# A long convolution on one core: column tiles of the product, the inverse transform and the statistics laid out anew

## The chip, the cores and the metric

The kernel runs on one core of one Trainium2 chip. A core has a matrix engine (TensorE, PE in the rows; its weight loads are PEld), a vector engine (VectorE, DVE), an activation engine (ScalarE, ACT), a general engine (GpSimd, POOL), a queue engine that issues transfers (SyncE, SP), and 16 DMA engines that carry them between HBM and the on-chip memory of 128 partitions. The metric is the device time of the whole program in microseconds; lower is better. Everything is float32.

## The reference: what must be computed

The input `x` is 64 images of 192 channels of 56x56. Layer 0 normalises `x` over 32 groups of six channels, convolves every channel with a 55x55 filter of its own (made by a small sine network from positions, times a decay), and adds. Layer 1 normalises the result, applies a factorised axial attention and adds again. Cut to what matters for the change:

```python
k = einsum('bchw,oc->bohw', sin(f2 * (W2 h + b2)), W3) * (exp(-distance_map * abs(deltas)) + shift)
xf = rfft2(gn(x), s); kf = rfft2(k, s)
y = irfft2(xf * kf, s)[..., 27:83, 27:83] + bias * gn(x)
x = x + y                        # layer 0
x = x + attention(gn(x), ...)    # layer 1: needs sums of x and of x*x over each group and image
```

`gn` takes mean and variance over the six channels of a group and the 56x56 pixels, per image.

## The kernel before, in words

The program has three stages: `filters` (makes the filters and stores their transform over one axis in HBM, `khat`), `convolution`, and `attention`. The change touches `convolution` and a few lines of `filters`; `attention` stays.

**Convolution works one channel per step, 192 steps.** A step's data is the channel in all 64 images. It lies as 112 partitions (56 rows of the image times two halves `p` of the batch) by 32 images x 56 columns. Over image rows the convolution is done by a transform of 42 frequencies, over columns as a Toeplitz product in each frequency:

- A, `forward` (L490, written out by `forward_out` on ACT L588 and, for units 0, 1 and 2, half of it on DVE L697): transforms the rows into `xhat`.
- B, `toeplitz` (L507, written out with the group's scale by ACT L603): for each of 42 frequencies a product of 120 x 64 (64 images) with 112 columns. Two frequencies stand beside each other in the array, at output columns 0 to 63 and 64 to 127.
- T, `turn` (DVE L707): a 32x32-blockwise transpose of the products, 128 x 2688 in two instructions.
- D, `inverse` (L520, added to `x` by `inverse_out`, DVE L719): four units of two accumulating products 128 x 112 x 448.
- R and S, `sums` and `square_sums` (DVE L725, L731): sums of the new `x` and of its squares over image columns; the squares are made by ACT (L611, Q).
- N, `bn` (DVE L638): 32 statistics instructions per group of six channels, for the next group, spread over steps 2 to 4 of a group; then V, Y, W, M, S the short chain that makes mean and scale.
- POOL makes the lower half of the Toeplitz operand from the upper half that was loaded (L467, L470).

**What sets the order.** Each engine's order in a step is written by hand in the tables `PE_STEP`, `ACT_STEP`, `DVE_STEP` and their variants for the fifth (`MEAN`) and sixth (`LAST`) step of a group. A step of the table handles channel n's products, channel n+1's forward transform and channel n-1's inverse. The engines run in order and meet by semaphores. 14 laps of 12 steps run as a loop, the first and last 12 steps stand outside it.

**The queue of SP** carries nearly all transfers of this stage, in one order per step: load the Toeplitz operand of channel n+2 (two transfers, of 48 and 8 partitions, in pieces of 448 bytes), store the finished channel n-2 (`x1`, 112 partitions), store its sums (`rsum`, after waits for R and S), wait until the store of `x1` has landed, load into the freed place the channel twelve later. `x` has twelve places, the Toeplitz operand three.

## Time and profile before

| | us |
|---|---|
| median of three runs | 5530.67 (5510.74 to 5538.52) |
| the profiled execution | 5522.3 |
| its span, first to last instruction | 5520.1 |
| mean granted TensorE clock | 0.958 of full |

The profile's page gives each engine's busy time and share of the span; the busiest is not by that the one that sets the time. Views by stretches show how busy each engine and the DMA engines are in a stage; the timeline shows the instructions of one engine in order of time, with the idle time before them and who ended it. The convolution lies between about 140 and 3690 us of the span, attention behind it.

### The profile page before, as it was taken

To read this page: it belongs to the slowest core of one execution; us is meant where nothing else is said; L and a number is where in the kernel's file an instruction comes from. 1 tells how busy PE (TensorE), PEld (TensorE's weight loads), DVE (VectorE), ACT (ScalarE), POOL (GpSimd) and SP (SyncE) were. 2 spreads that over 40 slices of the span, in tenths; PEclk is the share of its full clock that TensorE was granted. 3 is DMA by queue.
4 is the path that set the end of the run, shared out by engine and by line. 5 is a ranking of instruction groups with operands and counts; after the bars stand their busy time and mean duration, and the time that the engine had idled before them with its cause. 6 is when DMAs were issued, how large, how long until landed. Compare 5 with 4: busy or idle time off the path is not lost. (4 is left out here: it accounts for less than half of the span.)

```text
span 5520.1 us, 129154 instructions
## 1 busy us (share of the span) xinstructions
PE 4808.7 (87%) x46030; PEld 3639.0 (66%) x46030; DVE 4234.7 (77%) x6017; ACT 3929.8 (71%) x11570; POOL 2425.8 (44%) x2162
## 2 busy tenths in 40 slices
PE   5799899889998898988988989968888888888887
PEld 2566566566665566656656666648888887887886
DVE  3588878887788788878887888875767777677777
ACT  3677677777777777767767777747777777777774
POOL 3333333333333333333333333326666666666664
PEclk7899999999999999999999999988999999999998
DMA  4688787888787888877878788758777777777775
GB/s 133 106 154 157 140 155 148 146 149 148 148 155 141 156 150 146 151 143 150 154 140 156 148 144 149 131 116 152 181 177 176 180 177 176 180 178 179 178 178 141
DMA packets 1278143, 850.99 MB, mean 154 GB/s; under 512 B 1207839, under 2 KB 1208729, under 8 KB 1276848
## 3 DMA queue, kind: packets, MB, share of 16 engines
q1 hardware_dynamic: 1277456, 841.77, 76.1%
q8 instruction: 439, 7.19, 0.6%
q14 instruction: 248, 2.03, 0.1%
HBM read 517.98 MB, written 320.95 MB: 152 GB/s over the span
## 5 line engine op out<-in xcount | busy, mean ns | idle before, releaser
L588 ACT ACTIVATE c_xhat<-c_pa 64x252 f32<-64x252 f32 (+1 forms) x3456 | 1388.1, 402 | 569.0 <-PE c_pa L490 538.9
L467 POOL TENSOR_TENSOR c_toep<-c_toep,c_minus 56x2352 f32<-56x2352 f32 x192 | 790.5, 4117 | 2272.9 <-DMA c_toep<-khat 2272.9
L520 PE MATMUL c_pd<-c_prodT,c_inv 128*112 128x448 f32 x3072 | 1386.0, 575 | 127.2 <-DVE c_prodT L707 127.2
L603 ACT ACTIVATE c_prod<-c_pb,c_scale_of 128x224 f32<-128x224 f32 (+1 forms) x2304 | 891.6, 447 | 394.4 <-PE c_pb L507 379.3
L490 PE MATMUL c_pa<-c_fwd,s_x 114*64 114x168 f32 x12288 | 1121.0, 314 | 29.4 <-DMA s_x<-c_below 26.6
L507 PEld LDWEIGHTS c_pb<-c_toep,c_xhat 120*64 120x64 f32 x16128 | 856.6, 138 | 414.0 <-issue 402.1
L507 PE MATMUL c_pb<-c_toep,c_xhat 120*64 120x112 f32 x16128 | 1004.8, 263 | 141.0 <-ACT c_xhat L588 108.7
L490 PEld LDWEIGHTS c_pa<-c_fwd,s_x 114*64 114x64 f32 x12288 | 823.8, 139 | 303.4 <-issue 274.2
L1075 PE MATMUL t_psum<-t_weights,t_xT 112*96 112x140 f32 x7168 | 1014.8, 287 | 1.5 <-ACT t_vfeat L1204 0.9
L520 PEld LDWEIGHTS c_pd<-c_prodT,c_inv 128*112 128x112 f32 x3072 | 492.9, 180 | 603.9 <-issue 548.2
L1075 PEld LDWEIGHTS t_psum<-t_weights,t_xT 112*96 112x96 f32 x7168 | 879.1, 166 | 7.0 <-issue 1.3
L719 DVE TENSOR_TENSOR s_x<-c_pd,s_x 112x448 f32<-112x448 f32 x768 | 478.1, 623 | 369.5 <-PE c_pd L520 356.8
L697 DVE COPY c_xhat<-c_pa 64x252 f32<-64x252 f32 x1152 | 558.0, 484 | 184.4 <-PE c_pa L490 166.9
L707 DVE STREAM_TRANSPOSE c_prodT<-c_prod 128x1344 f32<-128x1344 f32 x384 | 604.0, 1573 | 84.8 <-issue 60.2
L927 POOL TENSOR_SCALAR t_xn<-t_x,t_cols 96x448 f32<-96x448 f32 x896 | 645.4, 729 | 0.2 <-issue 0.2
L1175 ACT ACTIVATE t_junk<-t_pturn 112x192 f32<-112x192 f32 x1792 | 591.9, 354 | 0.0
L1067 PE MATMUL t_pturn<-t_eye,t_xn 96*112 96x96 f32 x3584 | 447.6, 258 | 154.5 <-DVE t_E L1367 63.1
L1168 ACT ACTIVATE t_xT<-t_pturn 112x384 f32<-112x384 f32 x896 | 455.9, 509 | 159.2 <-PE t_pturn L1067 152.0
L1067 PEld LDWEIGHTS t_pturn<-t_eye,t_xn 96*112 96x112 f32 x3584 | 368.6, 140 | 194.1 <-issue 107.0
L1312 DVE SCALAR_TENSOR_TENSOR t_x<-t_x,t_bias,t_pterm 96x1792 f32<-96x1792 f32 (+1 forms) x256 | 469.7, 1835 | 0.0
L470 POOL COPY c_toep<-c_toep 56x2352 f32<-56x2352 f32 x192 | 455.1, 2370 | 0.0
L1014 POOL TENSOR_TENSOR t_x<-t_x,t_columns 96x448 f32<-96x448 f32 x384 | 431.2, 1137 | 50.5 <-DVE t_columns L1375 50.4
(138 smaller groups left out, 4497.5 us busy)
## 6 DMA issues: line engine op xcount, KB each, us to landing
c_toep<-khat SPq DMA_DIRECT2D x192, 882.0 KB
s_x<-in_x SPq DMA_DIRECT2D x192, 784.0 KB, 6.0
x<-s_x SPq DMA_DIRECT2D x192, 784.0 KB, 11.0
t_x<-x SPq DMA_DIRECT2D x128, 672.0 KB, 5.5
out<-t_x SPq DMA_DIRECT2D x128, 672.0 KB, 5.5
t_x<-x SPq DMA_DIRECT2D x128, 504.0 KB, 4.5
out<-t_x SPq DMA_DIRECT2D x128, 504.0 KB, 5.3
c_toep<-khat SPq DMA_DIRECT2D x192, 147.0 KB
```

The source lines that it names most:

```text
L467: nc.gpsimd.tensor_tensor(lower[:, :, :, 0], upper[:, :, :, 1], minus[0:W].rearrange("p (u v) -> p u v", u=1).broadcast_to([W, U, W]), ALU ...
L490: mm = pe.matmul(pa[HALF * j:HALF * j + HALF, k % 2, 4 * U * r:4 * U * r + 4 * U], x[0:KX, s, c, b0:b0 + HALF], fwd[:], start=True, stop=True)
L507: mm = pe.matmul(pb[HALF * half:HALF * half + B, k % PB_BANKS, 2 * W * r:2 * W * r + 2 * W], xhat[0:KT, par, u, :], toep[0:KT, at, u].rear ...
L520: mm = pe.matmul(pd[0:KP, k % 2, 0:VP // 2 * HB], inv[:, 2 * vh + r, :], prodT[:, VP // 2 * part:VP // 2 * part + VP // 2, vh + r, :], sta ...
L588: ins = nc.scalar.activation(dst, src, ACT.Copy)
L603: ins = nc.scalar.activation(dst, src, ACT.Copy, scale=scale_of[:, s:s + 1])
L697: ins = nc.vector.tensor_copy(dst, src)
L707: nc.vector.transpose(prodT[:, rows].rearrange("p v k b -> p (v k b)"), prod[:, n % 2, rows].rearrange("p v l -> p (v l)")).then_inc(turne ...
L927: eng.tensor_scalar(xn[:, slot, m], x[:, k, m].rearrange("p h w -> p (h w)")[:, CPX * c:CPX * c + CPX], cols[:, k, 3, m:m + 1], cols[:, k, ...
L1067: mm = pe.transpose(pturn[0:PX, bank(j, u), C * r + HC * h:C * r + HC * h + HC], xn[:, slot, h, at:at + PX], eye[0:HC, 0:HC])
L1075: mm = pe.matmul(psum[0:HC, 0, at:at + TERMS], xT[:, j % 2, block, HC * h:HC * h + HC], by_block[:, block, :], start=(block + h == 0), sto ...
L1175: ins = nc.scalar.activation(junk[:, u % 2, r], pturn[0:PX, bank(j, u), C * r:C * r + C], ACT.Square, accum_out=n2[:, UB * u + r:UB * u + ...
```

## The change

- **Layout.** The two halves of the batch now lie at partitions 0 to 55 and 64 to 119 instead of 0 to 111. Every load and store of `x`, `x1` and `rsum` becomes two transfers of 56 partitions. The eight unused partitions are cleared once, in `filters`.
- **Products in four 32-column tiles.** B takes one half of the batch (32 images) at a time and puts four frequencies beside each other (11, 11, 10 and 10 of them; two products are repeated to fill up): 88 products of 120 x 32 x 112 a step instead of 42 of 120 x 64 x 112. ACT writes each unit out with one instruction of 448 or 336 columns instead of two of 224 or 168.
- **One inverse pass.** With all frequencies of a half in one column of blocks, D needs no accumulation: per unit two products 128 x 64 x 448 beside each other (one for each half) instead of two accumulating ones 128 x 112 x 448. The transposes grow from 2688 to 3584 columns a step, in four instructions.
- **Forward copies.** DVE takes a part of two forward units instead of three; ACT takes the rest.
- **Gathered squares.** POOL adds the squares of the six channels of a group (`gather`), and DVE reduces them once per group, not once per channel; the rows of the other channels in `rsum` are zeros.
- **Statistics apart.** The statistics of a group's channels one to three and four to six are taken by separate instructions (64 of half the size per group), over five steps instead of three, with a semaphore for each half's loads.
- **Queues.** SP loads the next channel ahead of the store of sums and waits for the squares of a channel, not for their sum; the sums go out a step later. The two small loads of `below` move from SP's queue to ACT's.

```diff
-UH = U // 2
-VP = W // 2
-PITCH = 96
+QUARTER = 32
+U_PER = [11, 11, 10, 10]
+U_FROM = [0, 11, 22, 32]
+UQ = max(U_PER)
+VD = W // 4
 A_UNITS = [3, 3, 3, 3, 2, 2]
-B_UNITS = [4, 4, 4, 3, 3, 3]
-DVE_A = (0, 1, 2)
+B_UNITS = [4, 4, 3]
+DVE_A = (0, 1)
...
-DVE_STEP = "T0 A0 T1 D0 A1 N0 D1 A2 R0 N1 S0 D2 N2 D3".split()
+DVE_STEP = "H0 H1 A0 A1 R0 D0 G0 N0 D1 N1 D2 N2 D3 G1 S0".split()
...
                 def load_x(slot, c, channel):
-                    sp.dma_start(x[0:KP, slot, c, 0:HB * W], d["x"][channel].rearrange("p h b w -> (p h) (b w)"))\
-                        .then_inc(x_in[slot], 16)
+                    for p in range(2):
+                        sp.dma_start(x[HALF * p:HALF * p + H, slot, c, 0:HB * W],
+                                     d["x"][channel, p].rearrange("h b w -> h (b w)")).then_inc(x_in[slot][c // CS], 16)
...
                     if live(it, n - 2):
-                        os, oc = divmod((n - 2) % CI, CG)
                         sp.wait_ge(d_add, (it * CI + n - 1) * ND)
-                        sp.dma_start(x1[channel - 2].rearrange("p h b w -> (p h) (b w)"), x[0:KP, os, oc, 0:HB * W])\
-                            .then_inc(stored[n % 2], 16)
-                    if c == 4 and live(it, n + 2):
-                        load_below(1 - s, it * 2 + n // CG + 2)
-                    if live(it, n - 2):
+                        for p in range(2):
+                            sp.dma_start(x1[channel - 2, p].rearrange("h b w -> h (b w)"),
+                                         x[HALF * p:HALF * p + H, os, oc, 0:HB * W]).then_inc(stored[p][n % 2], 16)
+                    if live(it, n - 2 + CI) and live(it, n - 2):
                         sp.wait_ge(summed, channel - 1)
-                        sp.wait_ge(sq_summed, channel - 1)
-                        sp.dma_start(rsum[channel - 2].rearrange("a p h b -> (p h) a b"), rs[:, os * CG + oc])\
-                            .then_inc(sums_out[n % 2], 16)
-                        if live(it, n - 2 + CI):
-                            sp.wait_ge(stored[n % 2], 16 * (it * (CI // 2) + (n - 2) // 2 + 1))
-                            wait(sp, sums_out[(n - 1) % 2], 16 * (it * (CI // 2) + (n - 3) // 2 + 1))
-                            load_x(os, oc, channel - 2 + CI)
+                        sp.wait_ge(squared, channel - 1)
+                        for p in range(2):
+                            sp.wait_ge(stored[p][n % 2], 16 * (it * (CI // 2) + (n - 2) // 2 + 1))
+                        load_x(os, oc, channel - 2 + CI)
+                    if live(it, n - 3):
+                        old = (n - 3) % CI
+                        if old % CG == CG - 1:
+                            sp.wait_ge(sq_summed, it * 2 + (n - 3) // CG + 1)
+                        else:
+                            sp.wait_ge(summed, channel - 2)
+                        for p in range(2):
+                            sp.dma_start(rsum[channel - 3, :, p].rearrange("a h b -> h a b"), rs[HALF * p:HALF * p + H, old])\
+                                .then_inc(sums_out[(n - 1) % 2], 16)
...
+                def gather(it, n):
...
+                    first = n % CG == 0
+                    if live(it, n + 3):
+                        pool.wait_ge(toep_made, 2 * (it * CI + n + 4))
+                    pool.wait_ge(squared, it * CI + n + 1)
+                    if first:
+                        wait(pool, sq_summed, it * 2 + n // CG)
+                        nc.gpsimd.tensor_tensor(energy[:], square[:], ones[:].rearrange("p (o w) -> p o w", o=1)
+                                                .broadcast_to([KP, HB, W]), ALU.mult).then_inc(gathered, 1)
+                    else:
+                        nc.gpsimd.tensor_tensor(energy[:], energy[:], square[:], ALU.add).then_inc(gathered, 1)
...
-                    for r in range(B_UNITS[k]):
-                        for half in range(2):
-                            u = UH * half + sum(B_UNITS[:k]) + r
-                            mm = pe.matmul(pb[HALF * half:HALF * half + B, k % PB_BANKS, 2 * W * r:2 * W * r + 2 * W],
-                                           xhat[0:KT, par, u, :], toep[0:KT, at, u].rearrange("p v r -> p (v r)"),
+                    p, t = divmod(k, len(B_UNITS))
+                    for r in range(B_UNITS[t]):
+                        for q in range(4):
+                            u = U_FROM[q] + min(sum(B_UNITS[:t]) + r, U_PER[q] - 1)
+                            mm = pe.matmul(pb[QUARTER * q:QUARTER * q + HB, k % PB_BANKS, 2 * W * r:2 * W * r + 2 * W],
+                                           xhat[0:KT, par, u, HB * p:HB * p + HB], toep[0:KT, at, u].rearrange("p v r -> p (v r)"),
                                            start=True, stop=True)
...
-                    for r in range(2):
-                        mm = pe.matmul(pd[0:KP, k % 2, 0:VP // 2 * HB], inv[:, 2 * vh + r, :],
-                                       prodT[:, VP // 2 * part:VP // 2 * part + VP // 2, vh + r, :],
-                                       start=(r == 0), stop=(r == 1))
+                    for p in range(2):
+                        mm = pe.matmul(pd[HALF * p:HALF * p + HALF, k % 2, 0:VD * HB], inv[:],
+                                       prodT[:, p, VD * k:VD * k + VD, :], start=True, stop=True)
```

**TensorE, one ordinary step.** `c_pb` are the products, `c_pa` the forward transform, `c_pd` the inverse. Before:

```order
L507 MATMUL c_pb<-c_toep,c_xhat 64x112 x8
L490 MATMUL c_pa<-c_fwd,s_x 64x168 x6
L507 MATMUL c_pb<-c_toep,c_xhat 64x112 x8
L520 MATMUL c_pd<-c_prodT,c_inv 112x448 x2
L490 MATMUL c_pa<-c_fwd,s_x 64x168 x6
```

and now, in the table's order:

```order
L538 MATMUL c_pb<-c_toep,c_xhat 32x112 x28
L520 MATMUL c_pa<-c_fwd,s_x 64x168 x12
L538 MATMUL c_pb<-c_toep,c_xhat 32x112 x16
L520 MATMUL c_pa<-c_fwd,s_x 64x168 x6
L538 MATMUL c_pb<-c_toep,c_xhat 32x112 x12
L550 MATMUL c_pd<-c_prodT,c_inv 64x448 x2
```

The products have become twice as many and half as wide, they run on from one step's last unit into the next one's first (12 and 16 are the 28), and the inverse's two products per unit fill 64 columns each, side by side.

**SP, one ordinary step.** `s_x` is the place of a channel on the chip, `in_x` the input, `x1` the stored result. Before:

```order
L405 ISA [waits c_b_mm]
L405 DMA c_toep<-khat 48x42x112
...
L405 DMA c_toep<-khat 8x42x112
...
L425 ISA [waits c_d_add]
L425 DMA x1<-s_x 112x1792
L432 ISA [waits c_sq_summed,c_summed]
L432 DMA rsum<-c_rs 112x2x32
L397 ISA [waits c_sums_out0,c_stored1]
L397 DMA s_x<-in_x 112x1792
```

and now:

```order
L430 ISA [waits c_d_add]
L430 DMA x1<-s_x 56x1792
L430 ISA
L430 DMA x1<-s_x 56x1792
L436 ISA [waits c_squared,c_summed]
L409 ISA [waits c_stored10,c_stored00]
L409 DMA s_x<-in_x 56x1792
...
L445 ISA [waits c_summed]
L445 DMA rsum<-c_rs 56x2x32
```

The wait for the sums of squares is gone from the way between store and load, the store of sums stands behind the load, and each large transfer has become two.

## Rows read from the trace of the kernel before

**Rows 1.** By stretches: length; PE, PEld, DVE, ACT, POOL; clock, DMA share, GB/s.
```profile
1000.00:2000.00 1000.00, 899.57 (x8926) 605.06 (x8924) 822.83 (x1168) 725.68 (x1698) 348.73 (x109) 0.98 0.81 149
2000.00:3000.00 1000.00, 904.45 (x8991) 608.73 (x8986) 827.87 (x1185) 729.83 (x1708) 350.27 (x109) 0.98 0.81 149
```

**Rows 2.** SP's timeline: start, us, line, transfer; second and 184th channel's store.
```profile
222.24 2.01 SPq L425 DMA_DIRECT2D x<-s_x  x1
...
3560.53 1.77 SPq L425 DMA_DIRECT2D x<-s_x  x1
```

**Rows 3.** SP's timeline, one turn in an ordinary step.
```profile
2030.11 0.35 SPq L397 DMA_DIRECT2D s_x<-in_x  x1
2030.72 4.20 SPq L405 DMA_DIRECT2D c_toep<-khat  x2
2035.17 1.59 SPq L425 DMA_DIRECT2D x<-s_x  x1
2046.00 0.34 SPq L432 DMA_DIRECT2D rsum<-c_rs  x1
2046.67 0.35 SPq L397 DMA_DIRECT2D s_x<-in_x  x1
```

**Rows 4.** By stretches of 1 us, within that turn.
```profile
2030.00:2031.00 1.00, 1.00 (x4) 0.35 (x2) 0.00 (x0) 0.99 (x4) 1.00 (x1) 1.00 0.19 29
2032.00:2033.00 1.00, 1.00 (x20) 1.00 (x22) 1.00 (x2) 0.00 (x0) 1.00 (x2) 1.00 0.94 315
2038.00:2039.00 1.00, 1.00 (x5) 0.60 (x4) 0.33 (x1) 0.97 (x3) 0.00 (x0) 1.00 1.15 130
```

**Rows 5.** Waits of SP from 1000 to 3000 us: us in total, times, longest.
```profile
SPq L431 <- DVE c_rs L731: 886.9, 93, 15.4
SPq L412 <- ACT c_below L574: 190.0, 19, 11.9
```

**Rows 6.** By stretches: loads of 112 partitions alone, then of 96 partitions.
```profile
20.00:30.00 10.00, 3.10 (x8) 0.61 (x8) 9.41 (x21) 1.57 (x3) 0.00 (x0) 1.00 1.02 310
3697.00:3719.00 22.00, 4.76 (x24) 4.64 (x22) 16.03 (x7) 0.60 (x3) 0.00 (x0) 0.50 1.01 238
```

**Rows 7.** Groups, 1000 to 3000 us: count; busy us, mean ns; idle before.
```profile
L520 PE MATMUL c_pd<-c_prodT,c_inv 128*112 128x448 f32 x1741 | 785.8, 575 | 79.9 <-DVE c_prodT L707 79.9
L588 ACT ACTIVATE c_xhat<-c_pa 64x252 f32<-64x252 f32 (+1 forms) x1954 | 785.0, 402 | 320.5 <-PE c_pa L490 303.0
L603 ACT ACTIVATE c_prod<-c_pb,c_scale_of 128x168 f32<-128x168 f32 (+1 forms) x1304 | 504.7, 447 | 220.9 <-PE c_pb L507 211.8 <-DVE c_prodT L707 1.2
L467 POOL TENSOR_TENSOR c_toep<-c_toep,c_minus 56x2352 f32<-56x2352 f32 x109 | 448.8, 4118 | 1301.0 <-DMA c_toep<-khat 1301.0
L707 DVE STREAM_TRANSPOSE c_prodT<-c_prod 128x1344 f32<-128x1344 f32 x218 | 343.0, 1573 | 54.8 <-issue 38.0 <-ACT c_prod L603 13.4
L697 DVE COPY c_xhat<-c_pa 64x252 f32<-64x252 f32 x654 | 316.2, 483 | 85.1 <-PE c_pa L490 75.2
L638 DVE BATCH_NORM_STATS2 s_stats<-s_x 112x6 f32<-112x336 f32 x582 | 251.6, 495 | 1.7
L731 DVE TENSOR_REDUCE c_rs<-c_square 112x32 f32<-112x1792 f32 x109 | 218.8, 2007 | 0.0
```

**Rows 8.** Groups of the whole run: products now, and the form with 32 columns.
```profile
L507 PE MATMUL c_pb<-c_toep,c_xhat 120*64 120x112 f32 x16128 | 1004.8, 263 | 141.0 <-ACT c_xhat L588 108.7 <-issue 19.0 <-POOL c_toep L470 7.5
L1135 PE MATMUL t_chain<-t_ET_fsq,t_V 68*32 68x56 f32 x1024 | 27.6, 220 | 5.7 <-ACT t_ET_fsq L1234 1.0
```

**Rows 9.** SP's timeline in the last lap, where no `x` is loaded.
```profile
3607.91 0.33 SPq L432 DMA_DIRECT2D rsum<-c_rs  x1
...
3624.48 0.33 SPq L432 DMA_DIRECT2D rsum<-c_rs  x1
```

**Rows 10.** Timelines of DVE and PE where a lap begins: idle before, in brackets.
```profile
2143.73 1.58 DVE L707 STREAM_TRANSPOSE c_prodT<-c_prod 128x1344 f32<-128x1344 f32 x1 [5.47 <-issue]
...
2145.45 3.32 PE L520 MATMUL c_pd<-c_prodT,c_inv 128*112 128x448 f32 x4 [3.97 <-DVE c_prodT L707]
```

259 lines of the change are left out of this document (142 added, 117 removed).

## The prediction, written before the result was known

> **What bounds the kernel now.** I read the stretches first. In the convolution no engine is full: PE is busy 90% of the time, DVE 82%, ACT 73%, POOL 35%, and the DMA engines 81% [rows 1]. The stage is a pipeline with one channel per step; from the second store of a finished channel to the 184th it takes (3560.53 - 222.24) / 182 = 18.34 us a step [rows 2]. So two rings are to be looked for, one of computing and one of transfers, and the waits between them.
>
> The ring of transfers is in SP's timeline [rows 3]: load of `x` at 2030.11, the Toeplitz operand, the store, and once that has landed the next load at 2046.67. That is 16.56 us. The DMA engines are full for all of it but about two microseconds around the load's issue: share 0.19 at 2030, 0.94 at 2032, over 1 at 2038 [rows 4]. The ring of computing has the same length by chance: in the last lap, where no `x` is loaded and no statistics are made, a step takes 3624.48 - 3607.91 = 16.57 us [rows 9]. The other 1.8 us of the mean step come from where the rings hold each other: SP waits 886.9 us in 2000 for the sums of squares before it may load, and 190.0 us for `below` [rows 5]; DVE carries 32 statistics instructions in three of six steps; and each lap of 12 steps begins with a stall of DVE of 5.47 us, after which PE runs at half clock: four inverse matmuls take 3.32 us [rows 10]. With 109 steps in 2000 us, DVE has 15.1 us of work a step, PE 16.6, ACT 13.4, POOL 6.4 [rows 1].
>
> **The change, part by part, in us per step.**
>
> PE, inverse. 16 instructions take 785.8 / 109 = 7.2 [rows 7]. Half the passes at the same 448 columns side by side: -3.6, and at least -3.0 if the switch between tile shapes stays. PE, products: 84 instructions of 64 columns take 1004.8 / 192 = 5.2, that is 125 ns for a pair beside each other [rows 8]. The form with 32 columns exists in attention: 27 ns for each instruction, 108 for four, with 56 streamed columns [rows 8]. So four tiles do run together there. 44 groups of four at the 125 ns of today's pair are 5.5: +0.3. If four were no faster than one after the other (62 ns each) it would be 176 x 0.062 = 11.0: +5.7. I take +0.3, as the nearest row shows the tiles side by side. PE: 16.6 - 3.3 = about 13.3.
>
> DVE: transposes 3584 columns at 1573 / 1344 ns are 4.2 for 3.15, +1.05; one forward unit less, -2 x 0.48 = -0.97; squares' sums once in six, -2.01 x 5 / 6 = -1.67 [rows 7]. Statistics: 10.7 instructions of half size for 5.3 of 251.6 / 582 = 0.43; between 0.22 and 0.43 each, so 0 to +2.3; I take 0.26, as such instructions grow with their columns: +0.5. The wider chain of the mean: +0.3. Sum -0.8, DVE 14.3 (16.1 with the upper end). They are also spread, so that no step holds more than 16 of them. ACT: four instructions for two in a forward unit, +0.9; six of double width for twelve of 0.39, at least -0.9 by the small parts that go and at most -2.3, taken -1.3 [rows 7]: 13.0. POOL: one addition of 1792 columns, 4.12 x 1792 / 2352 = +3.1 [rows 7], hidden: POOL has 12 idle microseconds a step. It stands in POOL's queue behind the making of a Toeplitz operand, whose next one waits for a load anyway (1301.0 us in 2000).
>
> Computing would thus turn in about 15 (DVE's work and its waits), 20 in the mean step, and the lap's stall adds 0.5: 16.3 on average against 18.34. All that is worth something only if the transfers follow.
>
> The queue. Gone from SP's way to the load are the wait for the sums of squares, which need DVE late in a step (now the squares of ACT, mid-step), and `below`. So the transfer ring can run at its own length. With three Toeplitz places and twelve of `x`, a step's computing can lag the transfers by more than ten microseconds before SP has to wait; I cost the lap's stall and the mean step at nothing under this cover. Without the cover they are about 1.3 a step again.
>
> But the ring itself grows. 112 rows of 7168 bytes are 7 for each of 16 engines: at 310 GB/s [rows 6], 2.59 us, or 0.37 a row. 56 rows cannot be dealt evenly; some engine carries 4 of each half, 8 in all. Lower end: one row more, +0.37, for the load and the same for the store. Upper end: the loads of 96 partitions, also unevenly laid, move only 238 GB/s with all engines busy [rows 6], 14.9 per engine; 8 rows at that rate take 3.85: +1.26 each. I take the upper end for the load, where all engines start together on the same half, and the lower for the store, which engines reach at different times. Ring: 16.56 + 1.26 + 0.37 = 18.2. The six small issues more (0.6 each) stand behind the load, while its data flows: nothing; uncovered, at most +1.2.
>
> On that dealing, the trace has the 48 and 8 partitions of the Toeplitz load in two transfers [rows 3], which costs an issue more. The Trainium skill, "DMA: Bandwidth & Descriptors", section on why a DMA increments its semaphore by 16, says that a transfer uses the largest number of engines up to 16 that divides its outer dimension; by that estimate 56 rows use 14 engines with 4 rows each and two stand idle, which is the same 8 rows. No row here shows a transfer of 56.
>
> Sum: 182 steps of 18.2 for 18.34, -26. The last seven steps, without loads, are bound by computing: 15.2 for 16.5, -9. The start: clears of the spare partitions lie in the idle beginning of POOL, +1. From the profiled execution's 5522 us (its span is 5520, and the median of the runs 5531) that is 5488, rounded for what SP's unevenness may give: **5485 us**, 0.8% under the median. Half a per cent, 28 us, is about what a measurement of this kernel can tell from no change: within it is 5503 to 5558.
>
> **The rivals.**
>
> *The transfer ring grows by one row only.* For it: the single rate of 315 GB/s in a load of the kernel [rows 4] shows no penalty for how rows lie. Against: 238 GB/s for 96 partitions. Ring 16.56 + 0.74 = 17.3: 182 x -1.04 - 8 = -197, 5325 us. Chance 0.22.
>
> *Slower: engines meet on the same partitions, in both directions.* Of the upper half only the lower partitions are written, then only the others, so that engines crowd on few ways in; in the store too. The price is the upper end twice: 16.56 + 2.52 = 19.1, 182 x +0.74 - 8 = +127, 5650 us. It decides from a ring of 18.4 on. For it: 238 against 310; against, in the store: engines with fewer Toeplitz pieces get there 2 us earlier. Chance 0.18. The Trainium skill, "SBUF — State Buffer", section on the DMA port swizzle, states that partitions 32 apart share a port and that bandwidth goes by the ports reached; 56 partitions reach 8 of 16. By its 27 GB/s a port two engines would get 13.6 each, and 8 rows 4.2 us, an estimate from that page beyond my upper end; in both directions its ring would be 20.1 and the time 5835 us. The lower rate of 96 partitions in rows 6 agrees with its direction.
>
> *Four narrow tiles do not run together* with 120 rows and 112 columns: PE 13.3 + 5.4 = 18.7 and its waits of 1 to 2, over 20 a step: 5522 + 182 x 1.8 = 5850 us. For it only that the row in attention has fewer rows and columns. Chance 0.06.
>
> *The change gives what it means to:* the transfers hold nothing, and computing sets 16.3: -2.0 x 182 = 5155 us. Against: the ring of 16.56 is already full of data. Chance 0.04.
>
> **How the numbers follow.** The forecast's own case (ring 17.8 to 18.6, 5415 to 5560 us) has 0.50: 0.34 of it faster, 0.13 within half a per cent, 0.03 slower. With the rivals: faster 0.34 + 0.22 + 0.04 = 0.60; same 0.13 + 0.02 (the milder end of the second rival) = 0.15; slower 0.03 + 0.16 + 0.06 = 0.25. The range reaches down to the first rival and up to near the second: 5310 to 5640.
>
> **What would show it.** Right: the SP timeline turns evenly in 18.2 us, the share of the DMA engines stays near 0.8 or falls by two idle engines, PE falls under 80% with its idle time before the products ended by POOL's Toeplitz operand, and the wait of SP before the load is for its own store, not for DVE or ACT. The inverse's busy time halves, the products' stays near 1000 us. Wrong: SP waiting for the squares or for `d_add`; a ring of 17.3 or 19.1; a products' row of 60 ns for each instruction; transposes or statistics with means far over 1.1 and 0.3 us.

## The result, and the profile after

The changed kernel takes 5586.23 us, median of four runs (5580.82 to 5604.07), against 5520.70 (5509.42 to 5538.52): a ratio of 1.0135, 95% interval 1.0114 to 1.0157. It is slower by 1.35%. The forecast was 5485 us, faster; the time lies inside the range of 5310 to 5640 us, the sign is wrong. Ratios here and below are of the fast runs of both kernels; only in e8 are there others, two of its ten runs (6280 and 13862 us), and its median of 5538 counts them.

Where the time went, in the profiled executions (5602.3 us of span against 5520.1). From the second store of a channel to the 184th, SP's timeline of after:

```profile
225.25 2.54 SPq L430 DMA_DIRECT2D x<-s_x  x2
...
3638.88 2.38 SPq L430 DMA_DIRECT2D x<-s_x  x2
```

(3638.88 - 225.25) / 182 = 18.76 us a step, for 18.34 before [rows 2]: +75 us. The last eight steps, which load no `x`, take 109.7 us for 123.8: -14. The rest is at the edges: +3 to the second store, +5 behind the last, where the sum of squares now waits for POOL, and 13 in the attention stage, which the change does not touch and which took as long as before in the profile of f3 below (1829 us); that part is the variation of one execution.

The stage by windows (core's engines: busy us and instructions; then granted clock, share of the DMA engines, GB/s), after:

```profile
core 0: us, PE busy (x) PEld busy (x) DVE busy (x) ACT busy (x) POOL busy (x), PEclk, DMA share, GB/s
1000.00:2000.00 1000.00, 795.04 (x13552) 542.78 (x13548) 730.52 (x1393) 732.53 (x1442) 548.73 (x160) 0.89 0.84 145
2000.00:3000.00 1000.00, 798.06 (x13764) 547.67 (x13766) 731.75 (x1408) 742.32 (x1463) 548.58 (x160) 0.90 0.84 146
```

Against [rows 1] PE and DVE have become lighter: 15.0 and 13.8 us a step (18704 products, 176 a step, are 106.3 steps in 2000 us) for 16.6 and 15.1. But the DMA engines are busier, 0.84 for 0.81, while they move less, 145 for 149 GB/s. That pair of columns is the line to stop at: the same bytes cost more engine time. SP's waits from 1000 to 3000 us say that it matters:

```profile
SPq L436 <- DMA x<-s_x: 947.3, 159, 11.3
SPq L434 <- ACT c_square L650: 56.0, 24, 8.6
```

SP now waits for its own store and hardly for an engine, where before it waited for DVE and for `below` [rows 5]. The ring of transfers turns without slack. One ordinary turn, against [rows 3]:

```profile
2007.36 0.91 SPq L409 DMA_DIRECT2D s_x<-in_x  x2
2008.45 0.89 SPq L445 DMA_DIRECT2D rsum<-c_rs  x2
2009.61 3.73 SPq L417 DMA_DIRECT2D c_toep<-khat  x2
2013.58 2.33 SPq L430 DMA_DIRECT2D x<-s_x  x2
2025.72 0.87 SPq L409 DMA_DIRECT2D s_x<-in_x  x2
```

18.36 us from load to load, for 16.56 there. One turn in twelve, where the loop over the laps begins again, is another:

```profile
2191.19 0.87 SPq L409 DMA_DIRECT2D s_x<-in_x  x2
2192.24 0.89 SPq L445 DMA_DIRECT2D rsum<-c_rs  x2
2198.22 2.25 SPq L417 DMA_DIRECT2D c_toep<-khat  x2
2200.77 2.35 SPq L430 DMA_DIRECT2D x<-s_x  x2
2213.59 0.87 SPq L409 DMA_DIRECT2D s_x<-in_x  x2
```

It takes 22.40 us, because SP issues nothing from 2193.13 to 2198.22 and waits for nothing there: its record has the loop's branch, which ends at 2193.30, and the next instruction at 2197.95. Before, the Toeplitz load follows at once in the same place:

```profile
2136.26 1.03 SPq L397 DMA_DIRECT2D s_x<-in_x  x1
2137.96 4.30 SPq L405 DMA_DIRECT2D c_toep<-khat  x2
```

There it was DVE that stopped [rows 10]. Now the computing engines stop as well, for longer: DVE's idle time in which it waits for nothing was 38.0 us in 2000 before (its L707), now it is 69.9 (L750, below), and PE's before its products 4.6, now 119.8 (L538, below).

And the groups that the forecast had priced, 1000 to 3000 us (count, busy us, mean ns, idle before):

```profile
L538 PE MATMUL c_pb<-c_toep,c_xhat 120*32 120x112 f32 x18704 | 635.5, 276 | 204.7 <-issue 119.8 <-ACT c_xhat L627 46.4 <-POOL c_toep L481 23.6
...
L750 DVE STREAM_TRANSPOSE c_prodT<-c_prod 128x896 f32<-128x896 f32 x426 | 459.3, 1101 | 182.8 <-PE c_pd L550 85.5 <-issue 69.9 <-ACT c_prod L643 27.3
...
L550 PE MATMUL c_pd<-c_prodT,c_inv 128*64 128x448 f32 x1696 | 432.8, 589 | 80.5 <-DVE s_x L761 80.4
L496 POOL TENSOR_TENSOR c_energy<-c_energy,c_square 120x1792 f32<-120x1792 f32 x89 | 357.1, 4013 | 280.8 <-ACT c_square L650 278.2 <-POOL c_toep L481 1.1
```

### The profile page after: what moved, and what is told of

Read it like the earlier page. It is cut to its first block and busy times, and to the rows that moved or that the text cites. A ratio compares the mean times of both kernels' runs of the same rounds, so it can differ in the third digit from the quotient of the medians.

```text
span 5602.3 us, 168130 instructions
## 1 busy us (share of the span) xinstructions
PE 4489.2 (80%) x63758; PEld 3461.7 (62%) x63758; DVE 3975.3 (71%) x6945; ACT 4030.9 (72%) x10802; POOL 3198.7 (57%) x2357
## 3 DMA queue, kind: packets, MB, share of 16 engines
q10 hardware_dynamic: 768, 2.75, 0.4%
## 5 line engine op out<-in xcount | busy, mean ns | idle before, releaser
L538 PE MATMUL c_pb<-c_toep,c_xhat 120*32 120x112 f32 x33792 | 1136.7, 275 | 335.3 <-issue 189.0
L520 PE MATMUL c_pa<-c_fwd,s_x 122*64 122x168 f32 x12288 | 1164.9, 330 | 194.9 <-DVE c_xhat L741 163.5
L538 PEld LDWEIGHTS c_pb<-c_toep,c_xhat 120*32 120x32 f32 x33792 | 844.2, 115 | 718.2 <-issue 652.3
L520 PEld LDWEIGHTS c_pa<-c_fwd,s_x 122*64 122x64 f32 x12288 | 909.7, 147 | 591.0 <-issue 349.6
L478 POOL TENSOR_TENSOR c_toep<-c_toep,c_minus 56x2352 f32<-56x2352 f32 x192 | 790.8, 4119 | 794.3 <-DMA c_toep<-khat 790.0
L643 ACT ACTIVATE c_prod<-c_pb,c_scale_of 128x448 f32<-128x448 f32 (+1 forms) x1152 | 746.1, 668 | 504.5 <-PE c_pb L538 420.7
L750 DVE STREAM_TRANSPOSE c_prodT<-c_prod 128x896 f32<-128x896 f32 x768 | 827.7, 1101 | 314.8 <-PE c_pd L550 156.7
L496 POOL TENSOR_TENSOR c_energy<-c_energy,c_square 120x1792 f32<-120x1792 f32 x160 | 641.9, 4012 | 525.9 <-ACT c_square L650 521.3
L550 PE MATMUL c_pd<-c_prodT,c_inv 128*64 128x448 f32 x3072 | 783.6, 589 | 156.8 <-DVE s_x L761 154.7
L761 DVE TENSOR_TENSOR s_x<-c_pd,s_x 120x448 f32<-120x448 f32 x768 | 472.6, 616 | 296.6 <-PE c_pd L550 293.4
L679 DVE BATCH_NORM_STATS2 s_stats<-s_x 120x6 f32<-120x168 f32 x1984 | 499.8, 323 | 198.9 <-DMA s_x<-in_x 198.9
```

Of the source, the lines that this page charges most:

```text
L478: nc.gpsimd.tensor_tensor(lower[:, :, :, 0], upper[:, :, :, 1], minus[0:W].rearrange("p (u v) -> p u v", u=1).broadcast_to([W, U, W]), ALU ...
L496: nc.gpsimd.tensor_tensor(energy[:], energy[:], square[:], ALU.add).then_inc(gathered, 1)
L520: mm = pe.matmul(pa[HALF * j:HALF * j + HALF, k % 2, 4 * U * r:4 * U * r + 4 * U], x[0:KX, s, c, b0:b0 + HALF], fwd[:], start=True, stop=True)
L538: mm = pe.matmul(pb[QUARTER * q:QUARTER * q + HB, k % PB_BANKS, 2 * W * r:2 * W * r + 2 * W], xhat[0:KT, par, u, HB * p:HB * p + HB], toep ...
L550: mm = pe.matmul(pd[HALF * p:HALF * p + HALF, k % 2, 0:VD * HB], inv[:], prodT[:, p, VD * k:VD * k + VD, :], start=True, stop=True)
L643: nc.scalar.activation(dst, src, ACT.Copy, scale=scale_of[:, s, p:p + 1]).then_inc(b_out, 1)
```

## The experiments

A table of the ring of transfers goes with all of them. It is read from the trace's records of issues and landings between 1000 and 3000 us; each number is a median in us. "Slack" is the time from the store's landing to the next load's issue. The last column is the mean time of a 448-byte packet of the Toeplitz load, in ns.

| kernel | load, issue to landing | Toeplitz lands behind it | store lands behind that | ring | slack | packet |
|---|---|---|---|---|---|---|
| before | 5.95 | 8.68 | 1.74 | 16.42 | 1.65 | 61 |
| e1, before with the transfers split | 6.49 | 8.76 | 1.98 | 17.20 | 0.30 | 58 |
| e8, before with the tile moved | 5.87 | 9.66 | 1.69 | 17.25 | 0.17 | 68 |
| e11, before with both | 6.45 | 9.67 | 2.00 | 18.08 | 0.20 | 65 |
| after | 6.36 | 9.76 | 2.08 | 18.21 | 0.23 | 64 |
| e5, after with the tile moved back | 6.30 | 8.87 | 2.07 | 17.32 | 0.23 | 57 |

Medians do not show SP's stop behind the branch of a lap. In the 13 laps of the loop its median is 4.6 us in after, 4.7 in e5, 5.9 in e1 and 5.8 in e11; it is 0.24 us in before, e4 and e8, the kernels that load and store `x` in one transfer each. Where the split loads are cut to a row (e3, e9) it is 2.5.

### Which side sets the time: e1 to e4

Theory: the longer ring of transfers made the kernel slow, by its 56-row transfers. Rival: the computing side.

**e1**, the kernel before with split transfers:

```diff
-sp.dma_start(x[0:KP, slot, c, ...], d["x"][channel]...).then_inc(x_in[slot], 16)
+for p in range(2):
+    sp.dma_start(x[H * p:H * p + H, slot, c, ...], d["x"][channel, p]...).then_inc(x_in[slot], 16)
```

and the same for the store.

> The kernel before with one edit: the load of x and the store of x1 each go as two transfers of 56 partitions, as in the changed kernel, though into partitions 0 to 111. Theory (the longer ring of transfers made the changed kernel slow, and its length comes from the 56-row transfers): the ring of 16.56 us grows by one to three rows of 0.37 to 0.4 us, 0.4 to 1.2, and since the ring already shares the mean step of 18.34 us with other waits, the step grows by 0.3 to 1.0 us: 5575 to 5700 us, 5620 as the middle. Rival (the split costs nothing, the growth is the computing side of the change): within 0.5% of before, 5500 to 5550.

Measured: 5545.26 us, ratio 1.0050 (1.0030 to 1.0069). The ring grew by 0.78 us, 0.5 in the load and 0.2 in the store, and the slack took nearly all of it. That is 0.5% of the 1.35% that were to be explained; the time lies in the rival's range and under the theory's.

**e2**, the changed kernel with loads of 48 rows for 56 in each half:

```diff
-sp.dma_start(x[HALF * p:HALF * p + H, slot, c, ...], d["x"][channel, p]...)
+sp.dma_start(x[HALF * p:HALF * p + 48, slot, c, ...], d["x"][channel, p, 0:48]...)
```

> The changed kernel, but each half of x is loaded in rows 0 to 47 only (the other 8 of 56 rows are left out, the store is whole). 48 rows can be dealt evenly over 16 engines, three each, where 56 give some engine four. Theory (the ring of transfers of about 18.6 us sets the step): the fullest engines save two of their 8 rows, 2 x 0.4 us = -0.8 us a step, 182 steps: 5440 us. Rival (computing sets the step): 5570 to 5590.

Measured: 5641.16 us, 1.0210 (1.0187 to 1.0232). Fewer bytes, and slower than after. Neither theory allowed that. The packets of the Toeplitz load had grown to 68 ns: something other than the amount of `x` decided.

**e3 and e4**, both kernels with one row per load of `x`.

> The changed kernel, but each transfer of x's load in the convolution's steps brings one row instead of 56 (the rest of x is left out). This shows what computing would set with the transfers out of the way. Theory (my forecast's computing ring, 15 us in an ordinary step, 16.3 on average): 5586 - 182 x (18.65 - 16.3) = 5160 us. Rival (the computing side has grown as well, by waits that the forecast did not count): 17.5 us a step or more, 5375 us or more.

> The kernel before, with x's load in the convolution's steps cut to one row of one half. Its computing ring is 16.57 us in the last lap, with statistics and the mean step added 17.0 to 17.6. Theory (before was held by both rings together, 1.8 us of the step from their mutual waits): 17.3 us a step, 5521 - 182 x 1.04 = 5330 us. Rival (before is bound by computing alone): above 5480. The difference to the run without loads of the changed kernel is what the change gives computing: 1.0 us a step by the theory, 180 us.

Measured: e3 5390.01 us (0.9753, 0.9736 to 0.9770), e4 5542.11 (1.0040, 1.0024 to 1.0056). The second is the more instructive. Without a load to speak of, its ring is 13.55 us, and the kernel is no faster. SP's waits in e4:

```profile
SPq L431 <- DVE c_rs L731: 1189.9, 108, 19.6
SPq L412 <- ACT c_below L574: 243.8, 18, 14.5
```

What the ring gave up went into the wait for DVE (886.9 before [rows 5]). So **the kernel before was set by computing alone**, and the 18.34 us were no meeting of two rings: the transfers lay inside with 1.65 us to spare. In e3 SP still waited for its own store in most steps (880.2 us in 2000), so computing was not seen alone there; e9 comes nearer to that.

### The place of the Toeplitz tile: e5 to e8

The packets pointed to the operand itself. Its load is the same instruction in both kernels, but the tile is not where it was. The change made `stats` twice as large and `mean` 120 columns wide instead of 112; with that the tile moved from byte 113344 of a partition, a multiple of 64, to byte 114144, which is 32 past one.

**e5** moves it by 32 bytes; **e8** does the same to the kernel before, whose tile thereby leaves its multiple of 64:

```diff
 "mean": sb("mean", [KP, KP]),
+"pad": sb("pad", [KP, 8]),
```

> The changed kernel with 32 bytes of each partition left free behind the matrix of the mean. The change made two tiles ahead of the Toeplitz operand larger, so that it now begins at byte 114144 of a partition, which is no multiple of 64; before it began at 113344, which is one. Here it begins at 114176, a multiple of 64 again. The 448-byte packets that fill it take 64 ns on average in the changed kernel (66 without loads of x), 58 to 61 before. Theory A (the place of the tile makes its packets slow): the mean goes back to 58 to 61, 168 packets on the fullest engine times 5 ns = -0.9 us a turn of 18.8: 5420 us. Theory B (the packets are slow for another reason, contention): no change, 5575 to 5600.

> The kernel before with 32 bytes left free at the same place, so that its Toeplitz tile begins at a byte that is no multiple of 64. Theory A (the place matters): mean of the 448-byte packets up from 61 to 65 ns, ring of transfers from 16.4 to 17.4 us; as SP has 1.65 us of slack behind it (median), the kernel is slower by little: 5525 to 5580. Theory B: packets and time unchanged, 5510 to 5535.

Measured: e5 5489.48 us, 0.9941 (0.9923 to 0.9959); e8 5538.40, 1.0008 (0.9984 to 1.0032). Eight unused floats turn the sign of the whole change: 97 us. Theory A had put e5 at 5420: the ring did become 0.9 us shorter, but the mean step only 0.63 (18.76 to 18.13 us between the same stores as above), so the ring was not all that held the step. The queue of the transfers from 1000 to 3000 us (packets, MB, share of 16 engines), in after and in e5:

```profile
q1 hardware_dynamic: 308368, 285.24, 81.9%
```

```profile
q1 hardware_dynamic: 320246, 296.44, 79.4%
```

and in before and in e8:

```profile
q1 hardware_dynamic: 313228, 294.46, 80.2%
```

```profile
q1 hardware_dynamic: 311166, 292.21, 85.8%
```

Share x 16 x 2000 us over the packets is 85 ns for one in after and 79 in e5, 82 in before and 88 in e8. In the Toeplitz packets alone it is 64 against 57 ns and 61 against 68, and in the table the leg of the Toeplitz load is 0.9 to 1.0 us longer wherever the tile lies badly. The kernel before has slack for that and loses nothing; after has none.

Why 32 bytes matter, no run here shows. The Trainium skill, "DMA: Bandwidth & Descriptors", section on how a descriptor splits into AXI transactions, has a rule that fits: transactions begin at multiples of 256 bytes, and a descriptor that begins elsewhere needs more of them. Counted over the 126 pieces of the three tiles, a piece of 448 bytes touches 2.51 such blocks at 113344, 2.75 at 114144 and 2.50 at 114176: an estimate of +10%, where the packets show +12%. The page speaks of reads, and these are the places that are written, so it is an agreement in size only. Nor does the size tell which block counts: in blocks of 64 bytes the same pieces touch 7 at both good places and 8 at both bad ones, an estimate of +14% from the addresses.

**e6** issues the sums' stores ahead of the wait for the store, in five of six steps; **e7** has both edits.

```diff
 # after the store of x1, before the waits of the load
+if live(it, n - 3) and old % CG != CG - 1:
+    sp.wait_ge(summed, channel - 2)
+    sums_store()
```

> The changed kernel, but SP issues the two stores of row sums behind the store of x1, ahead of its wait for that store, in five of six steps (in the sixth, where squares' sums are waited for, they stay behind the load). In the changed kernel they stand between the load of x and the Toeplitz load: they land 6.2 us after their issue, behind the load's data, and put off the Toeplitz load's issue by 1.1 us. Before, they went out ahead of the load and landed in 1.55 us. Theory A (their packets of 128 bytes, 16 on an engine, cost the full queue 0.7 to 1.1 us a turn): 5586 - 184 x 5/6 x 0.9 = 5450 us. Theory B (they are hidden behind the load's data): 5575 to 5600.

> Both edits at once: the Toeplitz tile at a multiple of 64 bytes, the row sums issued early. If both costs are real the ring of transfers falls by 1.8 us from 18.8 to about 17.0, and the computing ring, which gave 5390 us in the run without loads of x, takes over at about the same length: 5370 to 5420 us, 5395 as the middle, faster than before by 2%. If neither is real: 5580.

Measured: e6 5623.37 us (1.0178, 1.0161 to 1.0195), e7 5479.64 (0.9919, 0.9895 to 0.9943). The theory on the sums fell: alone the edit is slower than after by 0.4%, and beside the aligned tile it changes 0.2%, less than the intervals. e7 was put at 5395 if both costs were real and at 5580 if neither was; only the tile's was. The ring of e6 is 18.48 us against 18.21, with the load landing no earlier (6.41). SP's stop at the lap is a microsecond longer there (5.65 us); why the rest is worse stays open.

### Both effects in the kernel before, and what computing allows: e9 to e12

> The kernel before with the two transfer effects of the change together, and none of its computing: x's load and store in two transfers of 56 partitions, and the Toeplitz tile at a byte that is no multiple of 64. One alone made the ring of transfers 0.8 us longer (time +0.5%), the other 0.8 to 1.0 (time +0.1%), each swallowed by the 1.65 us that SP has to spare. Theory: together they use the slack up; ring 16.4 + 0.8 + 1.0 = 18.2 in the median step, time 5580 to 5640 us, at least as slow as the changed kernel, which then owes nothing of its slowness to computing. Rival (the changed kernel's ring has a third part, of its own order of issues, of about 1 us): 5545 to 5570.

Measured for **e11** (the edits of e1 and e8 together): 5607.40 us, 1.0155 (1.0119 to 1.0190). This is the run that settles where the loss comes from. The kernel before, with all of its old computing and none of the new, becomes as slow as the changed kernel once it has the new transfers. Alone they cost 0.5% and 0.1%, together 1.55%: the first took the slack that hid the second. The split brings SP's stop at the lap with it, in e1 and here (5.8 us), so the three runs do not price that stop by itself.

> The changed kernel with the Toeplitz tile at a multiple of 64 bytes and x loaded in rows 0 to 47 of each half only. The same loads in the changed kernel as it is gave 5641 us, 55 more than whole loads, with 68 ns for a 448-byte packet against 64. Theory A (this came of the tile's place: with all 16 engines filled evenly more of them write the badly placed tile at a time): here the shorter loads save 0 to 0.8 us a turn, 5340 to 5490 us. Theory B (48 rows are worse by themselves, by how they lie): 5540 us, again 55 more than with whole loads.

Measured for **e10**: 5504.63 us, 0.9944 (0.9926 to 0.9962), the same as e5 with whole loads, and in the range of neither theory. The loss of time in e2 is not there beside the well placed tile, but its signs are: the Toeplitz packets take 61 ns for 57 (68 for 64 in e2), and the ring is 0.3 us longer (17.59 for 17.32; 18.51 for 18.21 in e2). The hoped-for gain of even loads is absent: the rows that some engines carry beyond others cost nothing that this kernel shows.

**e9** is e7 without loads of `x`.

> The kernel of both edits (Toeplitz tile at a multiple of 64 bytes, row sums issued early), with the loads of x in the convolution's steps cut to one row of each half. In the run without loads of the changed kernel SP still waited for its own store in most steps (turn 17.2 us, of which the Toeplitz load 12.3), so it did not show computing alone. Here that ring is 1 to 2 us shorter. Theory (computing sets 16.3 us a step, as forecast): 5479 - 184 x (18.1 - 16.3) = 5150 us. Rival (computing itself takes about 17): 5280 to 5330.

Measured: 5375.60 us, 0.9719 (0.9689 to 0.9749), more than both theories had. Between the same stores a step takes 17.58 us. SP waits for the squares (527.6 us in 2000) more than for its own store (428.6), so computing sets most steps here, not all. SP's timeline in e9, four stores:

```profile
2102.55 2.41 SPq L430 DMA_DIRECT2D x<-s_x  x2
...
2127.28 2.47 SPq L430 DMA_DIRECT2D x<-s_x  x2
...
2142.90 2.18 SPq L430 DMA_DIRECT2D x<-s_x  x2
...
2168.19 2.35 SPq L430 DMA_DIRECT2D x<-s_x  x2
```

They are 24.7, 15.6 and 25.3 us apart, and the next ones 14.6, 15.1, 14.2 and 17.5. The ordinary step is the 15 us of the forecast. The steps around the mean and the head of a lap are 20 to 25, and no other step makes up for them. In 2000 us PE is idle for 97.8 us while it waits for nothing that the profile shows, 0.9 us a step; before it was 4.6 us in all.

**e12** loads `x` one step later, into a place whose store was issued a step before; the statistics that would come too early move to later steps.

```diff
-if live(it, n - 2 + CI) and live(it, n - 2): ... load_x(os, oc, channel - 2 + CI)
+if live(it, n - 3 + CI) and live(it, n - 3):
+    for p in range(2): sp.wait_ge(stored[p][(n - 1) % 2], ...)
+    sp.wait_ge(summed, channel - 2); sp.wait_ge(squared, channel - 2)
+    load_x(ls, lc, channel - 3 + CI)
```

> The changed kernel with the Toeplitz tile at a multiple of 64 bytes, and the load of x one step later: SP loads into the place whose store it issued a step ago, and so need not wait for the store that it has just issued. For that the statistics of the next group's channels four to six move from steps 2 to 4 into steps 3 and 4 (10 of them more in the step of the mean, +2.5 us there). Theory (the turn is a chain of latencies, load, Toeplitz, store, landing, and not the engines' work): the chain is gone, computing sets the step at 16.3 to 17.0 us, plus 0.3: 5200 to 5330 us. Rival (the engines' own work, 15.0 us a step on average and more on the fullest, sets 17.5 or more): 5430 to 5490.

Measured: 5481.74 us, 0.9921 (0.9894 to 0.9948). The wait for the own store is gone, and SP waits for PE and DVE instead (669.4 and 220.7 us); a step takes 18.04 us against 18.13 in e5. The chain of latencies was not what was left: behind it stands computing with its heavy steps, 21.8 and 20.5 us on average where the mean is made and 25.3 where a lap begins.

### What holds computing: f1 to f6

In e5, DVE's timeline in the step of the mean, and POOL's over the same stretch:

```profile
2192.13 4.02 DVE L688 TENSOR_TENSOR c_part<-s_stats 120x64 f32<-120x64 f32 x1
2196.07 2.32 DVE L689 TENSOR_TENSOR c_part<-s_stats 120x64 f32<-120x64 f32 x1
2198.30 0.26 DVE L690 TENSOR_TENSOR c_part<-s_stats 120x64 f32<-120x64 f32 x1
```

```profile
2186.20 4.02 POOL L496 TENSOR_TENSOR c_energy<-c_energy,c_square 120x1792 f32<-120x1792 f32 x1 [3.51 <-ACT c_square L650]
2191.92 4.10 POOL L478 TENSOR_TENSOR c_toep<-c_toep,c_minus 56x2352 f32<-56x2352 f32 x1 [1.70 <-DMA c_toep<-khat]
2195.97 2.29 POOL L481 COPY c_toep<-c_toep 56x2352 f32<-56x2352 f32 x1
```

Three DVE instructions of the same shape take 4.02, 2.32 and 0.26 us. The first ends as POOL's L478 ends, the second as L481 ends. That is the rule and no single case: of the chain's instructions that fill `c_part`, `c_q` and `c_mv` in e5, 30 take over 0.8 us, and each of the 30 runs beside one of POOL's two instructions on `c_toep` and ends within 0.3 us of it; of the 287 that run beside none, none does. I first blamed the gathering (L496), whose 4.0 us is the same length; f1 and f4 were made for that.

**f1** cuts the gathering to one of 32 images (left out of the sum); **f4** splits it into four instructions. Both on top of e7.

> The kernel of both edits (5480 us) with POOL's gathering of squares cut to one of 32 images of each place (the rest of the sum is left out), so that POOL's 4.0 us instruction becomes a short one. Small instructions of DVE in the chain of the mean take up to 4.1 us beside it (usually 0.2), and ACT and PE stand behind that chain for 5 us in one step of six. Theory A (the gathering holds DVE and through it the mean step, 3 us in six steps): -0.3 to -0.6 us a step, 5370 to 5430 us. Theory B (transfers hide it): 5465 to 5495.

> The kernel of both edits with the gathering in four instructions of 8 images. If DVE's small instructions wait for one POOL instruction to end, they wait 1 us instead of 4: the maximum of the chain's instructions falls from 4.1 to about 1.2 us. Theory A: -2 us in six steps, 5410 to 5460 us. Theory B: 5465 to 5500.

Measured: f1 5458.88 us (0.9896, 0.9865 to 0.9927), f4 5464.47 (0.9908, 0.9871 to 0.9944). Gains of 0.2% over e7, within the intervals, and the chain of the mean is unchanged: its instructions take 6.4 us together in e7, 6.6 in f1, 6.3 in f4, with single ones of 4.1 to 4.2 us in all three. The gathering is not what stops DVE: in none of these kernels does it run beside the chain. The making of the Toeplitz operand stops it, and only where the chain falls beside it. In after that is rare, 7 slow instructions for the 30 of e5, and the chain takes 4.2 us there: moving the tile back moved the chain against POOL's work. The Trainium skill, "SBUF — State Buffer", section on who interferes with whom, states the rule: DVE and GpSimd share one pair of ports, and a DVE instruction with two inputs in SBUF contends with a GpSimd instruction that reads SBUF. The two rows of 4.02 and 2.32 us agree with it.

**f2** (on e7) and **f3** (on e12) move the chain of the mean from the head of its step behind the transposes and forward units:

```diff
-PE_MEAN = "B0 A0 A1 M0 B1 A2 B2 D0 ..."
+PE_MEAN = "B0 A0 A1 B1 A2 B2 M0 D0 ..."
-ACT_MEAN = "B0 A0 A1 V0 B1 A2 B2 A3 ..."
+ACT_MEAN = "B0 A0 A1 B1 A2 B2 V0 A3 ..."
-DVE_MEAN = "N0 N1 H0 V0 H1 A0 A1 D0 ..."
+DVE_MEAN = "H0 H1 A0 A1 N0 N1 V0 D0 ..."
```

> The kernel of both edits, with the chain of the group's mean moved from the head of its step to its middle in the orders of PE, ACT and DVE (one unit pair later, behind the transposes and DVE's forward units). In the run of both edits ACT waits 5.1 us for that chain in each such step (91.0 us in 18 times) and PE 2.5 to 3. Theory A (the chain at the head is why the mean step takes 20 to 24 us, 4 more than the 20 forecast for it where the transfers don't hold, and what it stops is not caught up): -3 us in six steps, -0.5 a step: 5390 to 5440 us. Theory B (it only moves the wait, or the ring of transfers hides it): 5465 to 5500.

> The same move of the mean's chain, in the kernel with the aligned Toeplitz tile and the load of x one step later, where SP waits for PE (669 us in 2000) and no longer for its own store: computing alone sets 18.04 us a step there. Theory A: all that the chain costs shows, -3 to -4 us in six steps: 5370 to 5400 us. Theory B: 5465 to 5500.

Measured: f2 5437.79 us (0.9848, 0.9813 to 0.9882), f3 5374.41 (0.9750, 0.9714 to 0.9785). Where the ring still turns (f2) the move gives 0.7%, where it does not (f3) 1.7%. The two groups of DVE in e5 and in f3:

```profile
L713 DVE TENSOR_SCALAR c_mv<-c_part 120x32 f32<-120x32 f32 x18 | 35.9, 1994 | 0.6
```

```profile
L713 DVE TENSOR_SCALAR c_mv<-c_part 120x32 f32<-120x32 f32 x19 | 3.4, 182 | 0.6
```

In f3 the chain's instructions take 3.4 us together and none over 0.43; in e12 it was 5.4. That is 2 us in six steps, 60 of the 107 us; the two steps in which the mean is made fell to 18.6 and 18.4 us. In f2, though, the chain still meets POOL (7.1 us together) and the kernel is faster all the same, so the place in the queues is worth something by itself. By what, no run shows: against e7 ACT waits longer for the chain there (103.4 us in 2000 for 91.0), and so does PE (107.0 for 44.4).

**f5** is f3 with the gathering in four; **f6** is f3 with the tile back where the change put it.

> All that helped in one kernel: Toeplitz tile at a multiple of 64 bytes, x loaded one step later, the chain of the mean in the middle of its step, the gathering in four instructions. The last gave -15 us with the transfers' ring in front (5464 against 5480); here computing sets the step, so it should give at least that: 5340 to 5365 us. If its 15 us were noise: 5365 to 5385.

> The kernel of f3 (5374 us), but with the Toeplitz tile where the change put it, at a byte that is no multiple of 64. The badly placed tile cost 97 us where SP waited for its own store (5586 against 5489) and 5 us where computing set the step (the kernel before). In f3 SP waits for PE 671 us in 2000, so theory A (the cost shows only where the transfers' ring decides): 5370 to 5400 us. Theory B (the fullest DMA engines are near their limit in f3 as well, 0.77 busy on average and more on the fullest): 5410 to 5470.

Measured: f5 5372.30 us (0.9729, 0.9705 to 0.9753), the same as f3; the four instructions give nothing. f6 5433.11 us (0.9835, 0.9819 to 0.9852): the tile costs 59 us even though SP never waits for its own store there. SP's waits in f6:

```profile
SPq L416 <- PE c_pb L538: 668.9, 82, 18.5
SPq L445 <- DVE c_rs L773: 215.2, 18, 17.2
```

Theory A of f6 was wrong: f3 keeps 14.8 to 15.5 us in its light steps and f6 needs 15.4 to 16.9. But no engine waits for a late transfer there either; the only such wait in 2000 us is POOL's for the Toeplitz load, 1.5 us. What has grown is idle time of PE in which it waits for nothing that the profile shows, in f3 and then in f6:

```profile
PE c_pb L538 <- issue: 105.4, 31, 7.8
PE c_pa L520 <- issue: 31.4, 14, 3.9
```

```profile
PE c_pb L538 <- issue: 127.7, 38, 8.6
PE c_pa L520 <- issue: 50.6, 21, 4.2
```

That is 0.4 us a step more, as much as the step has grown (17.52 to 17.94). How the tile's place does that, no run here shows. The DMA engines carry loads of instructions beside the transfers (queues q8 and q14, of kind `instruction`: 240 packets of 16 KB and 152 of 8 KB in 2000 us of after, 163 and 100 before), and they are busier in f6, 0.81 for 0.77. In the stop of SP from 2193.30 to 2197.95 us shown above one of 16 KB runs from 2193.96 to 2195.24 and one of 8 KB from 2196.05 to 2196.43. That engines wait for their own instructions in these stops is my guess from such rows, and not tested.

f3 and f5 compute all of the reference and beat both kernels: 5374 us, 2.5% under the kernel before and 3.8% under the change as it was made.

## Why the prediction was wrong, point by point

**What bounds the kernel before: wrong.** "The other 1.8 us of the mean step come from where the rings hold each other." e4 shows that they do not: with the loads gone the time stays. The 886.9 us of SP's wait [rows 5] were slack of the transfers, not a part of the ring. The step of 18.34 was computing, and the ring of transfers could grow by 1.65 us, its slack, before it set the step.

**The ring of transfers: the sum near by luck, two of its terms mis-sized and one missing.** The forecast had 16.56 + 1.26 (load) + 0.37 (store) = 18.2 from load to load. Measured are 18.21 to the store's landing and 18.50 from load to load, in the median. But the split cost 0.4 to 0.6 in the load, not 1.26, and 0.2 to 0.3 in the store. The 1.26 came from the loads of 96 partitions, which are six rows for each of 16 engines and so no case of uneven dealing. The 0.9 to 1.0 that fills the gap comes from the Toeplitz load (8.68 to 9.76 us in the table, 8.87 with the tile moved back), which the diff does not touch and which no sentence of the forecast priced. With its terms at their right sizes and without the tile the ring would have been 17.3, which was the first rival.

**"I cost the lap's stall and the mean step at nothing under this cover": the step by which the time missed.** Between 1000 and 3000 us the mean turn is 18.85 us, and the mean step over the whole stretch 18.76: 0.56 over the forecast's 18.2, times 182 steps, 102 us. The forecast with that is 5587, next to the median of 5586; that it is so near is partly luck, as these steps are those of the execution of 5604 us. Of the 0.65 us from 18.2 to 18.85 the ordinary turn has 0.3, and the turn at the lap another 0.3: it takes 22.1 us on average, 3.6 more than the median, or 47 us in 13 laps. That is no unevenness of computing. The stall was DVE's before and could be covered; here SP has one of its own, 3.9 to 6.0 us between two issues of the ring, and no place in `x` or in the Toeplitz operand covers the queue's own stop. The turns into the steps of the mean are 19.6 and 19.1 us, with 0.2 to 0.3 us from landing to next load as in the others: no engine holds them up, their loads of `x` and of the Toeplitz operand land later. No run takes the stop at the lap away, so its 47 us are read from the trace and not tested. The same unevenness is there with the tile moved back: 17.32 + 0.23 in the median and 18.13 in the mean. That e5 measures 5489 us is therefore no confirmation of 5485; it has a shorter ring and the same unevenness.

**Computing: the ordinary step right, the average wrong.** 15 us forecast, 14.2 to 15.6 in e9. The average was to be 16.3 and is 17.58 in e9, since the heavy steps take 20 to 25, not 20 once and 0.5 a step for the lap. The change gave computing 18.43 (e4) to 17.58, 0.85 us a step and not 2.0.

**The engines.** PE's inverse 7.2 to 432.8 / 106 = 4.1 us a step: -3.1, at its lower bound of 3.0, not 3.6. Products: 635.5 us over 18704 instructions, 34 ns each or 136 for four side by side, 5.98 us a step for 5.5 forecast; the four tiles do run together. Transposes 1.10 us each for 1.05. Statistics 0.25 us for the 0.26 taken. DVE 13.8 for 14.3, ACT 13.9 for 13.0, the gathering 4.0 us for 3.1. PE's clock fell from 0.98 to 0.90 of full, with PE idle for 20% of the time instead of 10; the forecast had no term for it.

**The signs announced.** Right: SP waits for its own store, and PE is just under 80%. Wrong: the share of the DMA engines rose to 0.84; the turns are not even; and the idle time of PE before its products is ended by the Toeplitz operand for only 23.6 of 204.7 us.

**The tail.** -14 us in the last eight steps for the -9 forecast, of which 5 are lost behind the last store to the gathering and its sum (6.0 us from the last store to the next stage's first issue before, 10.8 after).

**The rivals.** The second rival, slower with a ring of 19.1, had the sign but not the mechanism: a store of two halves lands 0.2 to 0.3 us later, so nothing meets in that direction. Its last estimate is also mis-added: 4.2 for 2.59 us in both directions makes a ring of 19.8 and, by the same sum, 5780 us, not 20.1 and 5835. The load's growth of 0.4 to 0.6 us is far from either. The first rival, a ring of 17.3, is what e5 has.

## What to carry to other kernels

A change that resizes a tile moves every tile behind it: compare the byte addresses of those that small packets fill, and if the DMA share rises while the GB/s fall, look there first. To learn which of two rings sets the time, cut the bytes of one and see what happens; a long wait of the queue is slack as easily as it is a bound. And places that let computing lag cover what the computing engines lose, not a stop of the queue that issues the transfers: look at the queue's own timeline where the loop begins again, and count with the mean turn, not with an ordinary one.

## What the hardware showed that was not expected

- 32 bytes of displacement of a tile in on-chip memory made 448-byte packets from HBM take 64 ns for 57, and 68 for 61, and were worth 97 us, 1.8% of this kernel.
- Small DVE instructions beside POOL's making of the Toeplitz operand take up to 4.1 us for 0.2. Beside a clear stretch of POOL none was over 0.43 us.
- Once in a lap of the loop an engine stops and waits for nothing that the profile shows: DVE for 5.2 to 7.1 us before, SP for 3.9 to 6.0 us in after. SP does so in every kernel here whose transfers of `x` are split, and in none where they are whole. Why, no run shows.
- Loads with a seventh of the bytes left out were slower by 0.7% on the badly placed tile (e2 against after) and the same on the well placed one (e10 against e5). The cause stays open, as does why the early sums (e6) made after slower.
